# First expert product with the weights stationary, in a fused attention and expert-choice kernel

## The edit

The operands of the first product trade places: 64 columns of an expert's first matrix are stationary, its 64 picked tokens move, and two such halves write the two halves of the output partitions. The result is the transposed hidden block, so `turn_hidden`, its banks and its copies go, and GELU writes `hid_T`. The four first products now stand in a row; the transposes of the second attention block (`turn1`), their copies and two value products change places; some banks are dealt anew.

```diff
     pe_steps = [...
-                "O01", "gather", "W1", "O12", "gates", "up1", "up2", "turn1", "up0", "h2", "h1", "up3", "h0", "dn1",
-                "h3", "dn2", "dn0", "dn3", "W0", "O10", "sc", "O02", "O11"]
+                "O01", "gather", "W1", "O12", "gates", "up1", "up2", "up0", "up3", "dn1", "dn2", "dn0", "dn3",
+                "W0", "turn1", "O02", "sc", "O10", "O11"]
     act_steps = [...
-                 "cV00", "cV01", "AT01", "AT00", "ce1", "exp1", "gelu2", "gelu1", "ch2", "gelu0", "gelu3",
-                 "ch0", "yh1", "yh2", "yh0", "yh3", "cW0", "moe_l"]
+                 "cV00", "cV01", "AT01", "AT00", "ce1", "exp1", "gelu1", "gelu2", "gelu0", "gelu3",
+                 "yh1", "yh2", "yh0", "yh3", "cW0", "moe_l"]
     dve_steps = [...
-                 "gate1", "gate0", "inv1", "attn1", "cW1", "AT10", "AT11", "ch1", "yl1", "ch3", "yl2", "yl0", "yl3",
+                 "gate1", "gate0", "inv1", "attn1", "cW1", "yl1", "yl2", "yl0", "yl3", "AT10", "AT11",
                  "moe", "res", "out0", "out1"]
...
-        WB = [bank[7], bank[4]]
-        UPB = [bank[2], bank[7], bank[0], bank[0]]
-        HB = [bank[7], bank[4], bank[3], bank[3]]
-        YB = [bank[4][:, 0:D], bank[1][:, 0:D], bank[2][:, 0:D], bank[0][:, 0:D]]
-        SB = bank[1].rearrange("p (t n d) -> p t n d", t=HT, n=2)
+        WB = [bank[3], bank[4]]
+        UPB = [bank[2], bank[7], bank[0], bank[3]]
+        YB = [bank[0][:, 0:D], bank[4][:, 0:D], bank[7][:, 0:D], bank[2][:, 0:D]]
+        SB = bank[4].rearrange("p (t n d) -> p t n d", t=HT, n=2)
...
             def up(i):
-                for j in range(2):
-                    e = 2 * i + j
-                    mm = pe.matmul(UPB[i][j * K:(j + 1) * K, :], picked[:, e * K:(e + 1) * K], w1_in[:, e, :],
-                                   start=True, stop=True)
-                return mm
-
-            def turn_hidden(i):
                 for f in range(FT):
-                    mm = pe.transpose(HB[i][:, f * P:(f + 1) * P], hid[:, i, f * P:(f + 1) * P], ident[:, :])
+                    for j in range(2):
+                        e = 2 * i + j
+                        for c in range(2):
+                            rows, o = slice(c * C, (c + 1) * C), f * P + c * C
+                            mm = pe.matmul(UPB[i][rows, f * P + j * K:f * P + (j + 1) * K], w1_in[:, e, o:o + C],
+                                           picked[:, e * K:(e + 1) * K], start=True, stop=True, skip_group_check=True)
                 return mm
...
+            def gelu(i):
+                return act.activation(hid_T[:, i, :, :].rearrange("p f s -> p (f s)"), UPB[i][:, :], ACT.Gelu_apprx_tanh)
...
+            pe.wait_ge(dve_step, dve_at["gate0"])          # ahead of up0; ahead of up3 it is inv1
...
             done("W0", turn_onehots(0))
-            done("O10", values_out(1, 0, 0, 0, first=False, last=True))
+            done("turn1", turn_attn(1))
+            done("O02", values_out(0, 1, 2, 0, first=False, last=False))
             pe.wait_ge(dve_step, dve_at["yl3"])
             pe.wait_ge(act_step, act_at["cW0"])
             done("sc", scatter())
-            done("O02", values_out(0, 1, 2, 0, first=False, last=False))
+            pe.wait_ge(dve_step, dve_at["AT11"])
+            done("O10", values_out(1, 0, 0, 0, first=False, last=True))
             done("O11", values_out(1, 1, 1, 1, first=False, last=True))
```

More of the change, by code:

```diff
@@ L178, in norm_attention_and_expert_choice_ffn_kernel @@
         picked = sb("picked", [P, E * K])
-        hid = sq[:, 0:1, :, :, :].rearrange("p g t (i j) d -> p (g t i) (j d)", i=2)
         hid_T = sq[:, 1:2, :, :, :].rearrange("p g t (i j) d -> p (g t i) j d", i=2)
@@ L547, in _ @@
             done("up2", up(2))
-            pe.wait_ge(dve_step, dve_at["attn1"])
-            done("turn1", turn_attn(1))
+            pe.wait_ge(dve_step, dve_at["gate0"])
             pe.wait_ge(load_1[0], 16)
             done("up0", up(0))
-            pe.wait_ge(act_step, act_at["gelu2"])
-            done("h2", turn_hidden(2))
+            pe.wait_ge(dve_step, dve_at["inv1"])
+            pe.wait_ge(load_1[3], 16)
+            done("up3", up(3))
             pe.wait_ge(act_step, act_at["gelu1"])
             pe.wait_ge(dve_step, dve_at["cW1"])
[L556 to L561, removed]
             pe.wait_ge(load_2[1], 16)
             done("dn1", down(1))
-            pe.wait_ge(act_step, act_at["gelu3"])
-            done("h3", turn_hidden(3))
+            pe.wait_ge(act_step, act_at["gelu2"])
             pe.wait_ge(load_2[2], 16)
             done("dn2", down(2))
-            pe.wait_ge(act_step, act_at["ch0"])
+            pe.wait_ge(act_step, act_at["gelu0"])
             pe.wait_ge(load_2[0], 16)
             done("dn0", down(0))
-            pe.wait_ge(dve_step, dve_at["ch3"])
+            pe.wait_ge(act_step, act_at["gelu3"])
             pe.wait_ge(load_2[3], 16)
@@ L714, in _ @@
             act.preload_act_table_set("gelu_apprx_tanh_and_others")
+            act.wait_ge(pe_step, pe_at["up1"])
+            done("gelu1", gelu(1))
             act.wait_ge(pe_step, pe_at["up2"])
[L716 to L720, removed]
+            done("gelu2", gelu(2))
+            act.wait_ge(pe_step, pe_at["up0"])
+            done("gelu0", gelu(0))
             act.wait_ge(pe_step, pe_at["up3"])
-            done("gelu3", act.activation(hid[:, 3, :], UPB[3][:, :], ACT.Gelu_apprx_tanh))
-            act.wait_ge(pe_step, pe_at["h0"])
-            done("ch0", act.activation(hid_T[:, 0, :, :].rearrange("p f s -> p (f s)"), HB[0][:, :], ACT.Copy))
+            done("gelu3", gelu(3))
             act.wait_ge(pe_step, pe_at["dn1"])
@@ L959, in _ @@
             done("cW1", onehot_rows(1))
[L960 to L964, removed]
             dve.wait_ge(act_step, act_at["yh1"])
@@ L967, in _ @@
                                                  in1=y_hl[:, 1, 0, :].bitcast(fp32r), op0=ALU.mult, op1=ALU.subtract))
-            dve.wait_ge(pe_step, pe_at["h3"])
-            done("ch3", dve.tensor_copy(hid_T[:, 3, :, :].rearrange("p f s -> p (f s)"), HB[3][:, :]))
             dve.wait_ge(act_step, act_at["yh2"])
@@ L978, in _ @@
                                                  in1=y_hl[:, 3, 0, :].bitcast(fp32r), op0=ALU.mult, op1=ALU.subtract))
+            dve.wait_ge(pe_step, pe_at["turn1"])
+            done("AT10", attn_T(1, 0))
+            done("AT11", attn_T(1, 1))
             dve.wait_ge(act_step, act_at["moe_l"])
@@ L983, in _ @@
             dve.wait_ge(dve_step, dve_at["res"])
+            dve.wait_ge(pe_step, pe_at["O10"])
             done("out0", dve.tensor_tensor(res_out[:, 0, :], res[:, 0, :], OB[0], ALU.add))
```

## What the kernel has to compute

```python
def _L0_ffn_ref(x, gate_w, w1, w2):           # T = 256, D = 128, 8 experts, HIDDEN = 512
    k = int(EXPERT_CAP * t / NUM_EXPERTS)     # 64 tokens for each expert
    probs = jnp.transpose(softmax(einsum('ntd,de->nte', x, gate_w)), (0, 2, 1))
    g, m = jax.lax.top_k(probs, k)
    xin = jax.vmap(lambda xb, mb: xb[mb])(x, m)
    h = jax.nn.gelu(jnp.einsum('nekd,edf->nekf', xin, w1))
    h = jnp.einsum('nekf,efd->nekd', h, w2)
    out = zeros.at[flat_idx].add(g[..., None] * h)

xn = _layernorm(x)
x = x + _L0_attn_ref(xn, ...) + _L0_ffn_ref(xn, ...)   # chunked linear attention, 8 heads of 128, chunks of 64
```

## Baseline

| | us |
|---|---|
| time, median of 3 runs | 55.44 (55.09 to 55.76) |
| span of the profiled execution, slowest core | 53.2 (the cores: 52.1 to 53.2) |
| PE busy | 44.7 (84%) |
| DVE busy | 34.9 (66%) |
| ACT busy | 32.6 (61%) |
| share of the chain that ended last: PE, ACT, DMA | 77%, 8%, 6% |
| granted TensorE clock | 0.998 to 1.000 on all cores |

### One profiled run, no edit

One profiled execution on the slowest core, in us unless ns is written; L12 is line 12 of the kernel. 1 busy time (PEld: TensorE's weight loads), 2 busy tenths in 40 slices (PEclk: granted clock), 3 DMA queues, 4 the chain that ended last, 5 costly groups with the idle time before them and its releaser, 6 DMA issues.

```text
span 53.2 us, 1112 instructions; the slowest of 8 cores (52.1 to 53.2 us)
## 1 busy us (share of the span) xinstructions
PE 44.7 (84%) x386; PEld 33.8 (64%) x388; DVE 34.9 (66%) x110; ACT 32.6 (61%) x111; POOL 11.3 (21%) x40
## 2 busy tenths in 40 slices
PE   0004699999999999989994999999999999999920
PEld 0002587725987695789923999785326489989910
DVE  0016868543899999998989999669775207340630
ACT  4500529756997999896999385997255760460200
POOL 4604878878874000000000000000000000000000
PEclk9999999999999999999999999999999999999999
DMA  0567999900001799999899999950000000000011
GB/s 0 126 91 200 320 271 274 373 31 0 0 6 49 145 139 188 403 320 305 259 348 265 302 320 366 360 206 3 0 0 0 0 0 0 12 0 0 0 44 55
DMA packets 3189, 7.69 MB, mean 145 GB/s; under 512 B 360, under 2 KB 1008, under 8 KB 3184
## 3 DMA queue, kind: packets, MB, share of 16 engines
q1 hardware_dynamic: 3184, 7.62, 48.5%
HBM read 7.48 MB, written 0.14 MB: 143 GB/s over the span
## 4 chain that ended last, share of the span: by engine, by line
PE 77%; ACT 8%; DMA 6%; DVE 2%; issue 2%
PE bank L398 11%; PE bank L429 7%; PE bank L441 7%; PE bank L342 7%; DMA xs_in<-xs 6%; PE bank L347 5%; PE bank L358 5%; PE bank L338 5%; PE bank L372 4%; PE bank L435 4%; ACT ex L620 4%; PE bank L363 4%; PE bank L352 3%; PE bank L381 2%; PE bank L392 2%; ACT kT L599 2%
## 5 line engine op out<-in xcount | busy, mean ns | idle before, releaser
L769 DVE SCALAR_TENSOR_TENSOR ahead<-probs_row,probs,tie 128x256 bf16<-128x256 f32 x16 | 6.7, 478 | 0.0
L398 PE MATMUL bank<-vS,AT 128*128 128x128 f32 x48 | 6.2, 279 | 0.0
L398 PEld LDWEIGHTS bank<-vS,AT 128*128 128x128 f32 x48 | 5.7, 192 | 0.1
L748 DVE TENSOR_TENSOR qk<-bank,rn 128x512 f32<-128x512 f32 x8 | 5.0, 682 | 0.0
L744 DVE TENSOR_REDUCE ssq<-sq 128x4 f32<-128x512 f32 x5 | 3.3, 682 | 2.3 <-ACT sq L589 2.3
L620 ACT ACTIVATE ex<-bank,neg_max 128x64 f32<-128x64 f32 x16 | 4.3, 369 | 0.4 <-DVE neg_max L774 0.4
L454 PE MATMUL bank<-ident,xc 128*128 128x128 f32 x1 | 0.5, 472 | 4.7 <-DVE xc L809 4.7
L358 PE MATMUL bank<-ident,qk 128*128 128x128 f32 x32 | 4.4, 274 | 0.0
L358 PEld LDWEIGHTS bank<-ident,qk 128*128 128x128 f32 x32 | 3.7, 141 | 0.8 <-DVE qk L748 0.5
L429 PE MATMUL bank<-w_in,picked 128*64 128x512 f32 x16 | 4.1, 611 | 0.0
L363 PE MATMUL bank<-wvo,xT 128*128 128x512 f32 x8 | 4.0, 606 | 0.0
(11 more groups left out here) (173 smaller groups left out, 98.3 us busy)
## 6 DMA issues: line engine op xcount, KB each, us to landing
w_in<-w SPq DMA_DIRECT2D x8, 512.0 KB, 12.3
probs_row<-probs_dram SPq DMA_DIRECT2D x2, 512.0 KB, 6.8
wqk_in<-wk_T SPq DMA_DIRECT2D x2, 256.0 KB, 4.9
wv_in<-wv SPq DMA_DIRECT2D x2, 256.0 KB, 6.6
wo_in<-wo_T SPq DMA_DIRECT2D x2, 256.0 KB, 6.6
wqk_in<-wq_T SPq DMA_DIRECT2D x2, 128.0 KB, 3.6
wqk_in<-wq_T SPq DMA_DIRECT2D x1, 256.0 KB, 5.0
xs_in<-xs SPq DMA_DIRECT2D x1, 140.5 KB, 3.0
```

Of the source, the lines that this page charges most:

```text
L398: mm = pe.matmul(OB[dst], AT[:, g, h, blk, :], vS[:, src, g * G + h, :], start=(first and h == 0), stop=(last and h == G - 1))
L748: return dve.tensor_tensor(qk[:, g, t, w, :].rearrange("p (h d) -> p h d", h=G), PJ[g][t][name][:, :].rearrange("p (h d) -> p h d", h=G), ...
L769: return dve.scalar_tensor_tensor(out=ahead[:, t, e, :], in0=probs_row[:, e, :], scalar=probs[:, t, e:e + 1], in1=tie[:, t, :], op0=ALU.su ...
```

## On the chip

Faster: a run takes 4.8% less time than it did.

| | before | after |
|---|---|---|
| time, us (median) | 55.44 | 52.42 (52.17 to 52.68) |
| ratio, 95% interval | | 0.9521 (0.9473 to 0.9568) |
| span of the profiled execution, slowest core | 53.2 | 50.4 (the cores: 49.4 to 50.4) |
| PE busy | 44.7 | 42.9 |
| TensorE matmul records | 386 | 484 |

What follows compares the result with a forecast made beforehand. TensorE alone was taken to bound the last stretch: -2.20 us for removed transposes and +0.71 for the new first products gave -1.49, so 55.44 became 53.95 us, range 53.5 to 54.8.

Steps and rivals of the forecast that it cites:

- The direction and the place: Stretch from 36.36 us on, TensorE alone setting the end: kernel faster by over 1%, chance 0.84.
- only TensorE counts there: From 36.36 us on the chain of waits lies on TensorE alone; VectorE and ScalarE release nothing late.
- the sixteen transposes go: Hidden-row transposes on TensorE, in pieces of 1.02, 0.59 and 0.59 us, are removed: 2.20 us less.
- no new wait appears: GELUs, scatter and attention-block copies each have enough other TensorE work to hide behind, so no new waits.
- The price of the new first product: Four first products go from 3.89 to 4.60 us, priced from attention scores (32 records, 1.15 us): 0.71 us added.
- what is not touched costs the same: Only removed and changed work enters the sum; the moved attention transposes keep their 0.59 us behind the second product.
- the scatter had not waited: Scatter did not wait with 0.33 + 0.95 us of work ahead; now it has 0.33 + 0.59 + 0.95.
- the end stays as long as before: After the scatter the same two value products remain, so the tail keeps its length.
- The way to slower: First products' 128 records cost 0.064 us each for weight loads, 8.2 us; kernel about 57.5 us; slower by over 1%: 0.06.

## Afterwards

### Why the kernel became 2.65 us faster, and why 1.49 us had been forecast

The main cause of the faster time: TensorE sets the end of this kernel and waits for no other engine in the last stretch, from the first expert product on; that stretch became 2.79 us shorter (14.87 to 12.08). 1.76 us is the sixteen transposes of the hidden block, 0.11 us each. About 1.2 us is eight changes between matmuls with 128 and with 64 stationary columns, 0.15 us each, which had stood around those transposes and around the turn of the attention block. Such a change adds its 0.15 us to the group of matmuls behind it, called a front here. The new first products give back 0.28, and the end gains 0.14.

**The direction and the place were right.** The forecast said that only TensorE counts there, that the sixteen transposes go and that no new wait appears. The size was not: 1.49 us less gave 53.95 us, in a range of 53.5 to 54.8, and 52.42 was measured. The chain of waits after the change is TensorE from 36.31 us to the last addition, and each GELU was ready before its reader.

**The price of the new first product was wrong; it is the larger mis-sized term.** The forecast took 1.15 us for each pair of experts from the attention scores, which have the same form, and so 4.60 us, 0.71 more than before. The four took 3.88 us: each of them 0.93 us, which is 0.029 us for each of its 32 records, and one front of 0.15. The GELUs, which start as the products end, stand at 37.44, 38.38, 39.31 and 40.24 us. The row of the scores held one group that had a product with 128 stationary columns ahead of it. Here is the same group in the kernel after:

```profile
28.94 1.08 PE bank L370 x32
```

That is 0.93 and one front of 0.15 us. The other 0.07 us of the 1.15 fall to the product ahead, whose own record is missing from the trace of the kernel before. Multiplying the row by four charged a front to each of four groups, of which only the first has one. The estimate from the row was 0.72 us too high.

**The step "what is not touched costs the same" was wrong.** The forecast left the four second products and the turn of the attention block at their old prices. They went from 3.79 to 3.50 us and from 0.59 to 0.44 with the same instructions, since each group now has one of its own width ahead of it. Together that is 0.44 us. The forecast also held that the scatter had not waited and that the end stays as long as before; 0.14 us came there. The first value product took 0.89 us behind the transposes instead of 0.95 behind the one-hot rows. The scatter took 0.93 instead of 1.01: before, its first weights were loaded at 47.90 us, 0.11 behind the copy of its one-hot rows, and now they are loaded at 45.08, 0.42 behind it.

**The sum in the right terms.** Transposes -16 x 0.11 = -1.76; first products 4 x (0.93 - 0.86) = +0.28; eight fronts -1.18 (0.30 on the old first products, 0.44 on their turns, 0.29 on the second products, 0.15 on the attention transposes); the end -0.14. That is -2.80 us, and the traces show -2.79 from the first product to the last addition. The sixteen transposes were removed at 2.20 us in the forecast, which holds 0.44 us of their own fronts, so those were counted; -1.49 and the two errors above, 0.72 and 0.58, make the same sum.

**What shows that it is the change of width.** With the four attention transposes spread one by one among the half-width products, the same work took 1.19 us longer, 0.15 for each of eight changes. Put together among them, with two changes, they cost 0.30 us more there. With the old first product, its transposes and its copies all in place, but in groups of one width, the kernel still became 1.8% faster than the kernel before (ratio 0.9823, 0.9746 to 0.9900). With the attention block turned one by one by products with 128 stationary columns instead of transposes, the cost remained (ratio 0.9851); with each such product cut in two of 64 columns, it was gone (0.9687), and each group behind was 0.15 us shorter. The Trainium skill, "TensorEngine Tiling (Array Packing)", section "Key Properties", states that changing the tiling mode, not just the tile, drains TensorE. These runs agree that such a change costs time, 0.15 us at the full granted clock. That the 0.15 us is a drain is that page's reading; the rows show only that the group behind is longer, and at most of the changes an idle time of the weight loads, 0.17 us in six of the ten in the kernel before.

**The way to slower did not come.** It would have had each record cost 0.064 us, the price in the second product, for its weight load: 8.2 us for the first products and 57.5 for the kernel. The second product moves 128 columns; without its front it is 0.055 us a record, and with 64 moving 0.029, so the price goes nearly with the moving columns, though each stationary block is used once. The same page of the Trainium skill, in "When to Use Tiling", lists the exchange the other way round: where the moving side is at most 64 wide, swap it with the stationary side and tile the columns. The trace agrees for the product by itself, 0.86 us for a pair of experts in the old form against 0.93 in the new, but the old result needed a turn of 0.44 us and up to two changes of width, and the new one needs none.

### What to carry to other kernels

Where TensorE is the chain, count the changes between full-width and half-width stationary blocks, at 0.15 us each here, and put groups of one width together; a new order alone, with six changes fewer and a shorter end, was worth 1.8% of this kernel with no instruction removed. A duration taken from a row holds the neighbour of that row: divide a long group by its records, or look for a second instance between other neighbours, before multiplying it. And work that leaves the end of the order may uncover copies that it had hidden: with the four attention transposes, 0.44 us, moved away from the end, the last value products took 1.96 us instead of 1.80, since they now started 0.05 us behind the copies that they read, and not 0.21.

### What the runs showed of the hardware that was not expected

- A change of stationary width between 128 and 64 columns costs 0.15 us in either direction: a transpose of 0.11 us took 0.26 when it stood alone among products with 64 columns, and the product behind it 1.08 us instead of 0.93. On the step from the second product to the bf16 one-hot rows it is less: four records take 0.33 us there and 0.22 behind a group of 128 columns.
- Sixteen fp32 products with 64 stationary and 64 moving columns, alternating between the halves of the output partitions, took 0.93 us, against 0.86 us for two with 64 stationary and 512 moving columns, though each needs its own weight load.
- The pause has no sure sign in the profile. In six of ten changes of the kernel before it is an idle time of 0.17 us before a weight load, put down to "issue"; in three it is 0.81 us with an engine named that had long been done; in one there is none.
